# Two-layer relational graph convolution: sums gathered two pairs ahead in layer two, and a new order of biases, transposes and carries

## The diff under test

A table read is now issued at the head of a layer-two step and the gather of sums, for two pairs ahead instead of one, at its end. On PE, the bias of the second dense layer comes ahead of the wait for the first layer's output, the edge transposes come ahead of the sum and of the destination spread, and the bias of the source product is one matmul of 512 columns ahead of the wait, instead of two of 256 behind it. On DVE the carry comes ahead of the masks.

```diff
-        bias1_parts = sb("bias1_parts", [P, D], BF16)
+        bias1_parts = sb("bias1_parts", [P, 2 * D], BF16)
@@ setup
-  (bias1_parts, b_f[0], D),
+  (bias1_parts, b_f[0], 2 * D),
@@ POOL, step
                         read_table(PAIRS + 1, PAIRS + 1)
+                        gather_sum1(PAIRS + 1, PAIRS + 1)
                         return
+                    if layer == 2 and next_pair(g, 2):
+                        read_table(e + 2, er + 2)
                     message(e, er, 0)
                     if layer == 1:
                         if next_pair(g, 2):
                             gather_x(e + 2, er + 2)
                         scatter_table(e, er)
-                    else:
-                        if next_pair(g, 1):
-                            gather_sum1(e + 1, er + 1)
-                        if next_pair(g, 2):
-                            read_table(e + 2, er + 2)
                     message(e, er, 1)
+                    if layer == 2 and next_pair(g, 2):
+                        gather_sum1(e + 2, er + 2)
@@ DVE, step
-                    if has_pair(g):
-                        masks(e, er)
                     if known(g) and g == PAIRS:
                         carry(PAIRS - 1, PAIRS - 1, 1)
                     elif first_sums(g):
                         carry(e - 1, er - 1, 1)
+                    if has_pair(g):
+                        masks(e, er)
@@ PE, step
-                        waits(pe, "pe", (o1_hi_ready, g + 1), (res_ready, g))
+                        waits(pe, "pe", (res_ready, g))
                         bias_two()
+                        waits(pe, "pe", (o1_hi_ready, g + 1))
                         layer_two(0)
...
-                    if has_pair(g):
-                        spread_dst(e, er)
                     if layer == 1:
                         waits(pe, "pe", (he_ready, e + 1))
                         ...            # the transposes of the edges
                     ...                # aggregate(e - 1, er - 1, 0, layer)
+                    if has_pair(g):
+                        spread_dst(e, er)
                     if layer == 1:
+                        mm(P1[1][:, :], ones[:, 0:P], bias1_parts[:, :], start=True, stop=False, skip_group_check=True)
                         waits(pe, "pe", (hTe_ready, e + 1))
                         for u in range(2):
-                            o = P1[1][:, u * D:(u + 1) * D]
-                            mm(o, ones[:, 0:P], bias1_parts[:, :], start=True, stop=False)
                             for k in range(K):
-                                last = mm(o, hTe[:, u, k, :], root1_sb[:, k, :], start=False, stop=(k == K - 1))
+                                last = mm(P1[1][:, u * D:(u + 1) * D], hTe[:, u, k, :], root1_sb[:, k, :],
+                                          start=False, stop=(k == K - 1), skip_group_check=True)
                         last.then_inc(eP_done, 1)
```

More of the change, by code:

```diff
@@ L281, in _ @@
                     pool.wait_ge(consts_in, 15 * 16)
-                    for dest, whole, n in ((w_parts[0], w_f[0], W), (w_parts[1], w_f[1], W), (bias1_parts, b_f[0], D),
+                    for dest, whole, n in ((w_parts[0], w_f[0], W), (w_parts[1], w_f[1], W), (bias1_parts, b_f[0], 2 * D),
                                            (bias2_parts, b_f[1], 2 * D)):
```

## The computation

```python
def rgcn_layer(x, src, dst, edge_type, W, root, bias):
    xj = x[src]
    out = x @ root + bias
    for r in range(16):
        mask = (edge_type == r)
        s = segment_sum(xj * mask[:, None], dst, N)
        cnt = segment_sum(mask, dst, N)
        h = s / maximum(cnt, 1)[:, None]
        # 64 blocks of 4 x 4: block-diagonal transform of the mean
        out = out + einsum('nbi,bio->nbo', h.reshape(N, 64, 4), W[r]).reshape(N, 256)
    return out

h = relu(layernorm(x))
y = relu(rgcn_layer(h, ..., W1, root1, bias1))
out = x + rgcn_layer(y, ..., W2, root2, bias2)
```

## Where the time went without the edit

| | before |
|---|---|
| time, median of 3 runs | 3169.83 us (3169.21 to 3172.55) |
| the profiled execution | 3174.23 us, its span 3172.5 us |
| PE busy | 2691.4 us (85%) |
| DVE busy | 2279.2 us (72%) |
| POOL busy | 2198.2 us (69%) |
| ACT busy | 1681.2 us (53%) |
| granted PE clock, mean | 0.991 of full speed |
| DMA, mean over the span | 150 GB/s |

### Profiler output for the unedited kernel

One profiled execution on the slowest core, in us unless ns is written; L12 is line 12 of the kernel. 1 busy time (PEld: TensorE's weight loads), 2 busy tenths in 40 slices (PEclk: granted clock), 3 DMA queues, 4 the chain that ended last, 5 costly groups with the idle time before them and its releaser, 6 DMA issues. The chain is left out here.

```text
span 3172.5 us, 68062 instructions
## 1 busy us (share of the span) xinstructions
PE 2691.4 (85%) x15942; PEld 2065.8 (65%) x16187; DVE 2279.2 (72%) x3605; ACT 1681.2 (53%) x3431; POOL 2198.2 (69%) x2209
## 2 busy tenths in 40 slices
PE   0299999999999999997888888888888877888887
PEld 0166666666666666675666666666666647888886
DVE  6677777777777777775777777777777765666665
ACT  0266666666666666664544444444454535666664
POOL 7366666565555656565777777777777767888886
PEclk9999999999999999999999999999999989999999
DMA  0344444444444444444555555555555545665664
GB/s 19 106 140 142 139 140 141 142 142 142 142 142 142 141 141 142 141 142 119 165 162 158 162 159 165 164 161 162 160 165 159 164 131 176 186 187 187 187 189 128
DMA packets 333159, 474.54 MB, mean 150 GB/s; under 512 B 72742, under 2 KB 263569, under 8 KB 332714
## 3 DMA queue, kind: packets, MB, share of 16 engines
q1 hardware_dynamic: 264114, 374.12, 36.2%
q0 software_dynamic: 68992, 99.82, 13.4%
HBM read 265.45 MB, written 209.94 MB: 150 GB/s over the span
## 5 line engine op out<-in xcount | busy, mean ns | idle before, releaser
L715 POOL TENSOR_TENSOR half<-prod 128x512 f32<-128x512 f32 x392 | 503.1, 1283 | 433.4 <-DVE prod L814 424.7
L814 DVE TENSOR_TENSOR prod<-banks,h_scaled 128x1024 f32<-128x1024 f32 x392 | 478.2, 1220 | 358.6 <-PE banks L1045 225.6
L912 ACT ACTIVATE hn<-x_sb,nnmr,nrstd 128x256 f32<-128x256 f32 x784 | 406.8, 597 | 0.8 <-DVE nnmr L801 0.8
L939 ACT ACTIVATE sums<-banks 128x256 f32<-128x256 f32 x392 | 148.3, 378 | 402.9 <-DVE msg L823 389.9
L718 POOL TENSOR_TENSOR msg<-half 128x256 f32<-128x256 f32 x392 | 286.3, 730 | 97.6 <-POOL half L715 76.5
L748 POOL DMA_INDIRECT h1in<-sum,idx_sum x196 | 305.6, 1559 | 53.8 <-issue 50.3
L1064 PE MATMUL banks<-msg,same_dst 128*128 128x256 f32 x784 | 263.2, 418 | 64.9 <-DVE msg L823 64.9
L846 DVE SCALAR_TENSOR_TENSOR o1T_lo<-banks,o1T_hi 128x1024 fp32r<-128x1024 f32 x196 | 240.0, 1225 | 93.1 <-ACT o1T_hi L931 92.9
L1025 PE MATMUL banks<-hT_hi,root_hi 128*128 128x512 f32 x784 | 285.4, 445 | 1.1 <-DVE hT_lo L838 1.1
L786 DVE BATCH_NORM_STATS2 nbn<-x_sb 128x6 f32<-128x512 f32 x392 | 259.0, 701 | 19.6 <-DMA x_sb<-in_x 13.7
L724 POOL DMA_INDIRECT xe<-in_x,ecol x196 | 191.8, 979 | 104.6 <-issue 62.2
(11 more groups left out here) (172 smaller groups left out, 6241.8 us busy)
## 6 DMA issues: line engine op xcount, KB each, us to landing
x_sb<-in_x SPq DMA_DIRECT2D x196, 512.0 KB
out<-x_sb SPq DMA_DIRECT2D x196, 512.0 KB, 2.8
sum<-sums SPq DMA_DIRECT2D x196, 256.0 KB, 3.0
p_src<-psrc_out SPq DMA_DIRECT2D x98, 256.0 KB
h1in<-p_src SPq DMA_DIRECT2D x98, 256.0 KB, 3.4
s1d<-sum SPq DMA_DIRECT2D x98, 256.0 KB, 3.0
s2d<-sum SPq DMA_DIRECT2D x98, 256.0 KB
etab<-edge_table SPq DMA_DIRECT2D x196, 32.0 KB, 2.0
```

Source lines behind the costliest of these rows:

```text
L715: G.tensor_tensor(half[:, :], prod[:, u, 0:2 * D], prod[:, u, 2 * D:4 * D], op=ALU.add).then_inc(half_ready, 1)
L814: V.tensor_tensor(prod[:, u, :].rearrange("p (i b o) -> p i b o", o=DB, i=DB), psum[3][:, :].rearrange("p (i b o) -> p i b o", o=DB, i=DB) ...
L912: last = A(hn[:, q, :], x_sb[:, r % 4, q, :], ACT.Relu, scale=nrstd[:, q:q + 1], bias=nnmr[:, q:q + 1])
```

## A guess before measuring

The prediction took PE to bound layer one and the loop through the gather of sums to bound layer two, with the third stage unchanged: 3169.8 - 49 - 38 = about 3083 us, range 3060 to 3125.

## Measured

New time over old: 0.9602, so faster.

The changed kernel took 3043.53 us (median of 4 runs, 3042.74 to 3044.77), against 3169.52 us for the kernel before: a ratio of 0.9602 (95% interval 0.9585 to 0.9618), 126 us less. The forecast was 3083 us with a range of 3060 to 3125; the direction held, the size did not.

A forecast was written before the change was run, and what follows sets the result against it.

The forecast's parts named there:

- PE sets the layer-one step: Layer one: PE, with little idle time beyond two bias waits, sets the 13.3 us step; 0.5 us on 98 steps, about 49 us.
- The second bias gives 0.1 us: Layer one, PE: moving the second dense layer's bias ahead of its wait gives 0.1 us a step, part of its gap seeming unrecorded.
- The edge part: Layer one, PE: destination spread and source-product bias fill a 0.45 us gap, two bias matmuls become one; 0.4 us a step.
- Layer two is a loop: Layer two: gather of sums, landing, ACT scaling, DVE product, POOL half, message and next gather add up to the 11.6 us step.
- the rival: Layer two, gather-alone run: PE's 0.62 us wait for DVE's carry also sets the step; under 20 us gained, no chance given.
- Cut, the loop leaves POOL's own work: Layer two: gathering two pairs ahead leaves POOL's 9.1 us plus about 2 of gaps, 11.2 us; saves 0.4 us on 97 steps.
- The slower way: Layer two: table reads and back-to-back messages leave POOL waiting for the second product; some 13 us a step, about 3260 us; slower 0.05.

## Afterwards

### Why the time fell by 126 us, and why the forecast was short

The main cause: three stretches lay on the paths that set the steps of the two edge layers, and each part of the change that shortened one paid for itself. They are PE's wait ahead of the bias of the second dense layer, PE's way from that layer's last matmuls to the source product, and in layer two the loop through the gather of sums. With the second bias alone moved ahead of its wait the kernel took 26.6 us less than before, with the edge order on PE alone 46.0 us less, with the gather two pairs ahead alone 52.0 us less. The sum, 124.6 us, is the whole to within what the runs resolve (about 5 us each): with these three together and the old order on DVE the kernel took 3044.61 us against 3172.27, 127.7 us less. The carry ahead of the masks is worth nothing that was measured.

- *PE sets the layer-one step, so what its waits lose comes off the time.* This held. The step fell from 13.306 to 12.550 us, 0.756 us on 98 steps, 74 us, and layer one lost 73. The forecast had 0.5 us and 49 us.
- *The second bias gives 0.1 us, since part of the gap looks like an unrecorded matmul.* This step failed in size. Of the 0.42 us idle ahead of this bias 0.16 remained after the move; the rest, 0.26 us, was PE standing for the first dense layer's output. With this part alone the layer-one step shortened by 0.27 us. The weight loads of this bias, all recorded, show the same: from the block expansion's load to the bias's it was 0.781 us before and 0.535 in the changed kernel.
- *The edge part fills a gap of 0.45 us with the destination spread and a bias and drops one bias: 0.4 us.* This was mis-sized too; alone it gave 0.51 us. I measured the hole instead of the path. What sets the start of the source product is: end of the second dense layer, transposes, ACT copy. In one step of the kernel before, the spread stood ahead of the transposes (0.21 us, 805.65 to 805.86) and a gap of about 0.1 us in front of it (the eight matmuls before it took 1.05 us to the spread's start, where the same eight take 0.95 to the transposes in the changed kernel). Behind the copy stood two biases of about 0.11 us each, of which one is now beside the copy and the other gone. Together that is 0.53 us by the starts of one step. On the mean of some 70 steps the starts of the weight loads give 0.50: 0.40 ahead of the transposes and 0.11 for the dropped bias, with 0.01 lost between.
- *Layer two is a loop: the gather of sums, its landing, the scaling on ACT, the product on DVE, POOL's two additions (half and message), and the next gather.* This held. In one step of the kernel before the links follow each other: gathers 3.42 us, landing 2.97, scaling 0.91, product 1.23, half 1.29, message 0.72, and 0.98 between them, 11.52 us from gather to gather, where the mean step is 11.60. With only the table reads and the gathers moved on POOL, the gather two pairs ahead, layer two went from 1146.7 to 1092.9 us, though PE's wait for the carry of DVE, the rival, stayed at 0.63 us a step. The loop was not made shorter: in the changed kernel ACT still starts scaling 3.0 us after the gather's row has ended, but POOL has another 8.1 us before it reads the product. Part of the loop does not show in POOL's rows: a gather's row ended at 2004.69 us and ACT could start scaling only at 2007.66. The Trainium skill, Perfetto Trace Analysis, "DMA Instruction — SWDGE (GPSIMD)", says that such a row ends when the descriptors are generated and not when the data has moved. The 2.97 us here agree with that.
- *Cut, the loop leaves POOL's own work, 11.2 us.* The mechanism held, the size was off: the step is 11.04 us. The operations were 9.1 us as summed; the gaps are 1.90 us a step and not "about 2", and the sum itself was wrong: 9.1 and 2 make 11.1, not 11.2. Gaps of about 0.3 us had been allowed between operations that depend on each other, and the halves had 0.09 us of idle time ahead of them on the mean (11.7 us in 128). So 0.57 us a step were saved and not 0.4: 55 us, not 38. That POOL is the limit was tested by taking about 1.3 us of its work out of each step, leaving half of the products out of the message: layer two lost another 26.5 us, and POOL then waited for products again. The step came to 10.72 us, so the rest of layer two, PE's loop with it, did fit below POOL's 11.04 as forecast.
- *The slower way, table reads and messages back to back that leave POOL waiting for the second product,* did not come about: in 700 us of the changed kernel's layer two no wait for a product is listed for POOL.

Two under-sized terms in layer one (49 us forecast, 73 found) and one in layer two (38 forecast, 55 by the step and 58 by the stretch) account for the distance of 40 us between forecast and result. They erred in the same direction, and the range had 42 us for gains given back but only 23 for gains larger than the gaps that were read.

### What to carry to other kernels

When an operation that other engines wait for moves up, add up all that leaves the path ahead of it and behind it, not the idle time shown at its end. Where matmul records are missing, look at the starts of the weight loads before discounting a gap. Before sizing a loop that is cut, sum the next engine's busy rows and its idle rows per step, leaving out the wait that the cut removes: here POOL's rows of the kernel before give 9.12 + 1.73 us, 10.85 us a step, where 11.04 came out and 11.2 was forecast. A row that names what ended a wait can name the wrong one of two that ended together: compare the starts over many steps.

### What the runs showed of the hardware

- On POOL, an indirect DMA of 128 rows took 1.559 us of the engine for the gather that adds into its destination, and 0.979 to 1.054 us for those that only gather or scatter, whether a row is 1,024 bytes (0.979 and 1.054 us for the two gathers of x) or one index (0.985 us). In layer two most of these DMAs had 0.20 to 0.31 us of issue in front, 0.26 to 0.34 us on the mean; an arithmetic operation right behind one started within 0.02 us in the steps looked at.
- The gather that adds was followed by the engine that waits for it (ACT) 3.0 us after its POOL row had ended, on the mean of the steps read in either kernel (2.65 to 3.61 us).
